# Two early loads issued by another engine, and a last tile made and stored in two halves

### What is the reference?

```python
h = rmsnorm(hidden_states, ln1_w)          # x * rsqrt(mean(x*x) + eps) * w
zxbcdt = h @ w_in.T                        # the first weights belong to this product
...
h = silu(gate) * up                        # feed-forward, ternary weights
out = oct_ternary_linear(hp, w_down)       # the last product
x = _layernorm(x + out)                    # over 512 features, no weight
```

### What does the change do?

ScalarE instead of SyncE issues the load of the first norm's weight row and of the first half of the first weights, before its first sum of squares. SyncE goes on with the second half of these weights and the other x tiles directly behind x tiles 0 and 1. In the last product, tile 7 is made in two halves of 256 columns, each with its own 22 matmuls, in banks 7 and 0. VectorE adds and takes statistics of each half, aggregates both, normalizes each half and lets SyncE store each one (two stores of 128 KB in place of one of 256 KB). A small buffer holds the two halves' statistics.

```diff
-        sb("line_fill", [P, 8])
+        bn_last = sb("bn_last", [P, 2, 6])
+        sb("line_fill", [P, 24])
...
             for n in range(2):
                 sync.dma_start(xr[:, n, :], x_rows[tile(n), :]).then_inc(x_first[n], 16)
-            sync.dma_start(ln_row[:, 0, :], ln_rows[:, 0, :]).then_inc(ln_in[0], 16)
-
-            sync.dma_start(wraw[:, 0, 0:D], w_stream[0, :, 0:D]).then_inc(w0_in, 16)
             sync.dma_start(wraw[:, 0, D:], w_stream[0, :, D:]).then_inc(w_in[0], 16)
             load_x(1)
...
-            for n in range(TILES):
+            for n in range(TILES - 1):
                 sync.wait_ge(y_rows, n + 1)
                 sync.dma_start(out[tile(n), :], xr[:, n, :]).then_inc(y_out, 16)
-            sync.wait_ge(y_out, 16 * TILES)
+            for q in range(2):
+                cols = slice(q * D // 2, (q + 1) * D // 2)
+                sync.wait_ge(y_rows, TILES + q)
+                sync.dma_start(out[tile(TILES - 1), cols], xr[:, TILES - 1, cols]).then_inc(y_out, 16)
+            sync.wait_ge(y_out, 16 * (TILES + 1))
...
+            act.dma_start(ln_row[:, 0, :], ln_rows[:, 0, :]).then_inc(ln_in[0], 16)
+            act.dma_start(wraw[:, 0, 0:D], w_stream[0, :, 0:D]).then_inc(w0_in, 16)
             mean_square1(0)
             mean_square1(1)
...
-                for m in range(OM):
-                    pe.matmul(ps[4 + i % 4][:, :].rearrange("p (k d) -> p k d", k=OCT), FH[:, m, tile(i)],
-                              DN[:, :, m, :], start=m == 0, stop=False)
-                    mm = pe.matmul(ps[4 + i % 4][:, :].rearrange("p (k d) -> p k d", k=OCT), FL[:, m, tile(i)],
-                                   DN[:, :, m, :], start=False, stop=m == OM - 1)
-                mm.then_inc(facc_ps, 1)
+                parts = 2 if i == TILES - 1 else 1
+                for q in range(parts):
+                    lo, hi = OCT * q // parts, OCT * (q + 1) // parts
+                    bank = ps[(4 + i % 4, 0)[q]][:, 0:OD * (hi - lo)].rearrange("p (k d) -> p k d", k=hi - lo)
+                    for m in range(OM):
+                        pe.matmul(bank, FH[:, m, tile(i)], DN[:, lo:hi, m, :], start=m == 0, stop=False)
+                        mm = pe.matmul(bank, FL[:, m, tile(i)], DN[:, lo:hi, m, :], start=False, stop=m == OM - 1)
+                    mm.then_inc(facc_ps, 1)
...
-            for i in range(TILES):
+            for i in range(TILES - 1):
                 dve.wait_ge(facc_ps, i + 1)
...
+            i = TILES - 1
+            for q in range(2):
+                cols = slice(q * D // 2, (q + 1) * D // 2)
+                dve.wait_ge(facc_ps, i + 1 + q)
+                link(dve.scalar_tensor_tensor(out=xr[:, i, cols], in0=ps[(7, 0)[q]][:, 0:D // 2], scalar=oscale[:, 2:3],
+                                              in1=xr[:, i, cols], op0=ALU.mult, op1=ALU.add))
+                link(dve.bn_stats(bn_last[:, q, :], xr[:, i, cols]))
+            link(dve.bn_aggr(mv[:, i % 2, :], bn_last[:, :, :]))
+            dve.tensor_scalar(veps[:, i % 2, :], mv[:, i % 2, 1:2], EPS, None, ALU.add).then_inc(var_ready[1], 1)
+            dve.wait_ge(rln_ready[1], i + 1)
+            for q in range(2):
+                cols = slice(q * D // 2, (q + 1) * D // 2)
+                dve.tensor_scalar(xr[:, i, cols], xr[:, i, cols], mv[:, i % 2, 0:1], rln[:, i % 2, 0:1],
+                                  ALU.subtract, ALU.mult).then_inc(y_rows, 1)
```

### What did one profiled run look like?

The page is one execution under the profiler, slowest core; times in us unless marked ns, Lnnn a source line. Parts: engine busy times, 40 slices in busy tenths (PEclk is TensorE's granted clock), DMA queues, the critical chain, the costliest instruction groups (busy, mean ns, idle before and its releaser), DMA issues.

```text
span 503.3 us, 6048 instructions
## 1 busy us (share of the span) xinstructions
PE 488.8 (97%) x2229; PEld 395.3 (79%) x2229; DVE 222.4 (44%) x356; ACT 156.5 (31%) x251; POOL 181.8 (36%) x178
## 2 busy tenths in 40 slices
PE   8999999999899999999999999999999999999995
PEld 7878767676678888888888888888788888888884
DVE  3787997689871111111111154222776221212453
ACT  6558655233322221302212152222113433331000
POOL 4424789679640211303122131111223343433010
PEclk9989999999999999999999999999999999999999
DMA  8320243000003534223252324320000000000111
GB/s 294 129 77 9 66 158 116 0 1 1 1 0 115 147 82 129 72 74 90 67 151 59 106 69 126 102 86 10 1 1 0 1 0 1 0 1 1 64 42 63
DMA packets 32470, 31.63 MB, mean 63 GB/s; under 512 B 15552, under 2 KB 25792, under 8 KB 32448
## 3 DMA queue, kind: packets, MB, share of 16 engines
q1 hardware_dynamic: 32448, 31.34, 20.3%
HBM read 27.06 MB, written 4.26 MB: 62 GB/s over the span
## 4 chain that ended last, share of the span: by engine, by line
PE 81%; DVE 6%; issue 4%; POOL 4%; ACT 2%; DMA 1%; SPq 0%; POOLq 0%; DVEq 0%; ACTq 0%
PE ps L769 18%; PE ps L771 18%; PE ps L770 18%; PE ps L1044 8%; PE ps L1043 8%; PE ps L1075 3%; PE ps L1073 3%; DVE xn L1089 1%; POOL RH L421 1%; DVE yg L1243 1%; DMA xr<-x_rows 1%; PE ps L777 1%; POOL RL L423 1%; DVE AL L1316 1%; DVE S L1230 1%
## 5 line engine op out<-in xcount | busy, mean ns | idle before, releaser
L769 PE MATMUL ps<-AH,WH 128*128 128x512 f32 (+1 forms) x320 | 123.4, 386 | 0.5 <-DVE AL L297 0.5
L770 PE MATMUL ps<-AL,WH 128*128 128x512 f32 (+1 forms) x320 | 122.0, 381 | 0.0
L771 PE MATMUL ps<-AH,WL 128*128 128x512 f32 (+1 forms) x320 | 121.9, 381 | 0.0
L513 POOL TENSOR_TENSOR WL<-wraw,WH 128x1024 fp32r<-128x1024 f32 x18 | 43.2, 2400 | 150.9 <-ACT WH L688 117.9
L1288 DVE TENSOR_TENSOR hraw<-gbuf,ps 128x512 f32 (+1 forms) x28 | 19.3, 688 | 121.0 <-PE ps L771 121.0
L769 PEld LDWEIGHTS ps<-AH,WH 128*128 128x128 f32 x320 | 60.8, 190 | 13.0 <-issue 1.1
L770 PEld LDWEIGHTS ps<-AL,WH 128*128 128x128 f32 x320 | 60.7, 190 | 11.5 <-issue 0.2
L1043 PE MATMUL ps<-AH,GU 128*128 128x512 f32 (+1 forms) x184 | 69.7, 382 | 0.0
L771 PEld LDWEIGHTS ps<-AH,WL 128*128 128x128 f32 x320 | 60.7, 190 | 11.4
L1044 PE MATMUL ps<-AL,GU 128*128 128x512 f32 (+1 forms) x184 | 69.3, 380 | 0.0
L522 POOL TENSOR_TENSOR FL<-gbuf,FH 128x512 fp32r<-128x512 f32 x22 | 28.5, 1294 | 50.2 <-ACT FH L750 50.2
(11 more groups left out here) (148 smaller groups left out, 691.4 us busy)
## 6 DMA issues: line engine op xcount, KB each, us to landing
wraw<-w_stream SPq DMA_DIRECT2D x25, 512.0 KB, 3.7
GU<-gu_table SPq DMA_DIRECT2D x64, 88.0 KB, 3.3
out<-xr SPq DMA_DIRECT2D x8, 256.0 KB, 2.0
xr<-x_rows SPq DMA_DIRECT2D x3, 512.0 KB, 6.9
oraw<-oct_raw SPq DMA_DIRECT2D x1, 1056.0 KB, 10.0
wraw<-w_out SPq DMA_DIRECT2D x2, 512.0 KB, 3.5
DN<-dn_table SPq DMA_DIRECT2D x32, 32.0 KB, 2.0
gu_table<-tpos SPq DMA_DIRECT2D x2, 352.0 KB, 3.2
```

The lines of the kernel that those rows point to most:

```text
L513: pool.tensor_tensor(WL[:, slot, :], wraw[:, slot, :], f(WH[:, slot, :]), ALU.subtract).then_inc(w_lo, 1)
L769: pe.matmul(out_ap, sH, mH, start=start, stop=False)
L770: pe.matmul(out_ap, sH, mL, start=False, stop=False)
L771: return pe.matmul(out_ap, sL, mH, start=False, stop=stop)
```

### How long did it take before?

| what | number |
|---|---|
| median of 3 runs | 504.06 us |
| the profiled execution's own time | 505.32 us |
| its span in the trace | 503.3 us |
| mean granted TensorE clock | 0.996 |
| TensorE busy | 488.8 us (97%) |
| VectorE busy | 222.4 us (44%) |
| start interval of the last product's 512-column matmuls | 0.23 us, 22 to a tile |
| DMA traffic from 3 to 17 us | about 400 GB/s at its highest |
| a store of the output, 256 KB, issue to landing | 2.0 us |

### What was expected?

The prediction took TensorE, busy 97% of the span, to set the pace, with waits at each end. About -0.5 us at the end and +0.3 us at the start made -0.2 us: 503.8 us, no change, range 502.8 to 505.2 us.

### Did it help?

New time over old: 1.0029, so close to no change.

| what | before | after |
|---|---|---|
| median, 21 runs each | 503.8 us | 505.9 us |
| lowest and highest | 502.36, 506.96 | 503.98, 507.41 |
| ratio, 95% interval | 1 | 1.0029 (1.0016 to 1.0043) |
| span of the profiled execution | 503.3 us | 503.0 us |
| mean granted clock of the profiled execution | 0.996 | 1.000 |

The kernel became slower by 0.3%, which is 1.5 us by the ratio (the medians differ by 2.1 us). The spans of the two profiled executions say the opposite. They are single executions, and the 21 executions of either kernel spread over 4.6 and 3.4 us, so the two traces are compared stage by stage and not by their ends.

A forecast was written before the change was run, and what follows sets the result against it.

The forecast's parts named there:

- Within 1%: Whole kernel: the time stays within 1% of the time before, chance 0.95; faster by over 1% 0.02, slower 0.03.
- the sign: Whole kernel: start and end together -0.2 us, slightly faster, called no change at 503.8 us.
- +0.3 us for the start: Start: delay by the moved loads, less at most 0.1 us from earlier x tile loads, counted as +0.3 us.
- -0.5 us for the end: Last tile in two halves: shorter sum, statistics and store, less costs of narrower matmuls and normalization, about -0.5 us.
- that term: Start: weight row and first weights, 512 KB, travel beside the first two x tiles; may cost 0.2 to 0.8 us.
- My strongest way to slower: Start: added loads share transfer engines evenly with both x tiles, which land 1.3 us later; 505.0 us; no chance given.
- the earlier loads of the next x tiles: Start: issued about 0.9 us earlier, but ScalarE can't use them before 9.08 us; at most 0.1 us gained directly.
- 44 narrow matmuls: Last tile: 44 matmuls of 256 columns cost 0.3 us more than 22 of 512.
- addition and statistics of the second half: End: only the second half's remain, 0.75 + 0.69 falls to about 0.72 us, a gain near 0.7 us.
- normalizing in two steps: End: two steps of about 0.3 us, so the last store is issued perhaps 0.1 us later.
- the last store: End: the last store carries 128 KB, a gain of about 0.2 us.

### Why was the prediction wrong?

The prediction was 503.8 us, no change, and 502.8 to 505.2 us; the time is 505.9 us, 0.3% slower. Within 1% was right, the sign was not. It added +0.3 us for the start and -0.5 us for the end. The traces show +0.8 us, and -0.1 us or nothing, and the measured +1.5 us holds 0.7 to 0.8 us more that had no term.

**The main cause is at the start.** ScalarE's two loads, 512 KB, travel beside the first two x tiles and delay them, and ScalarE, whose sums of squares the first norm needs, waits for these tiles: with only that part of the change the ratio is 1.0024 (1.0006 to 1.0041), with only the halves at the end 1.0003 (0.9986 to 1.002). The first sum of squares begins at 4.3 to 4.6 us in every profile with both loads moved, and at 3.3 to 3.6 us with SyncE issuing all; with ScalarE's loads held back until both squares were done it was 3.37 us although everything else was as early as in the changed kernel. At the end of the start stage, ScalarE's first dtT step, three profiles with the start as before stand at 29.24, 29.74 and 29.35 us, three with both loads moved (and 17 and 10 transposes of the constant on TensorE, as before) at 30.36, 30.27 and 30.03 us: means of 29.44 and 30.22 us, 0.8 us late. Executions in which the clock hardly fell say the same: with only the start changed, the two with a mean granted clock of 0.999 or more took 504.8 us on average, the nine of the kernel before on that chip 503.9.

**The step of the prediction that failed first was the size of that term.** It allowed 0.2 to 0.8 us for it and counted +0.3 for the start as a whole; the profiles show 0.8 us. The x tiles share the transfer engines about evenly with ScalarE's loads: from 3 to 4 us SyncE's queue moved 0.40 MB before; after, it moved 0.20 MB and ScalarE's 0.17. And over the first two microseconds of traffic less moved in all, 531 KB against 652. Tile 0's sum slips by 1.0 us or more (3.58 to 4.61 and 4.72) whether one or two loads lie in the other queue, and tile 1's sum slips by 1.6 us (4.40 to 5.98), by the second load. The Trainium skill, page "DMA: Bandwidth & Descriptors", section "Queues, rings and completion order", says that each transfer engine goes round-robin between the queue rows that have work; the trace agrees, with 0.20 and 0.17 MB from the two queues in that microsecond, and since tile 0's sum began at 4.72 us with 256 KB in ScalarE's queue and at 4.61 us with 512 KB. My strongest way to slower described just this (the tiles 1.3 us late, 505.0 us); I had given it too little weight in the likeliest case.

**That the earlier loads of the next x tiles bring nothing** was right. They were issued at 2.18 us instead of 3.13, and ScalarE took them at 10.27 us, behind its own work on the transposed second tile (9.78), without waiting for them. What was on the chain of waits before, 6.02 us of transfer that landed at 9.15 us, was level with ScalarE's own work, which ended at 9.08. That was partly luck: in two other profiles with the start as before, ScalarE did wait for these tiles, 0.85 and 0.32 us, so there an earlier issue would bring something.

**The end was mis-sized too.** I counted -0.5 us; it is -0.1 us at most: from VectorE's addition of tile 6, the last but one, to the end of the span it takes 10.4 to 10.5 us in every profile with halves and 10.5 to 10.6 us in every one without (10.47 and 10.54 in the two compared). Term by term: 44 narrow matmuls cost 0.35 us where I had 0.3 (5.34 against 4.99 us between the additions); addition and statistics of the second half gave 0.53 where I had 0.72, as 256 columns take 0.48 and 0.43 us against 0.75 and 0.69 for 512, so a fixed part stays; aggregating two halves costs 0.03; normalizing in two steps costs 0.18 where I had 0.1 (0.73 against 0.55); and the last store gave 0.1 where I had 0.2 (2.36 against 2.46 us from the end of the normalization to the end of the span). 0.35 - 0.53 + 0.03 + 0.18 - 0.10 = -0.07. Even that doesn't reach the total: from the MLP's first gate activation (148 us) to the end it takes 354.9 us with and without halves, because the kernels with halves are 0.1 us longer in between, which no run explains. With the halves alone the ratio was 1.0003.

**Start and end make +0.7 to 0.8 us; the measured difference is +1.5 us.** What the rest is stays open; two things in the mixer can make it, and both are shown in size but not in frequency. The first is a tie. In the mixer's chunk loop, near 109 us, VectorE's scaling of rows and a GpSimd multiply begin within 0.06 us of each other. In some profiles VectorE's step takes 0.74 us, in others 1.88 us, and the stage is 1.0 us longer then. It went either way in kernels with the late start, and whether the shift of the start changes how often is not shown. With a wait on GpSimd that lets VectorE go first in both kernels, their means are 504.16 and 504.63 us: +0.5 us, uncertain by 0.4. That would fit if the tie were the rest, but the kernel before was not faster with the tie decided (ratio 1.0004), and with the wait its clock was lower.

The second is the granted clock. In the profiled execution of the kernel before it was 0.50 between 36 and 38 us while TensorE was busy, which made that stage 1.5 us longer (119.20 against 117.74 us) and its span longer than the changed kernel's. The 21 executions of either kernel fall into two groups about 2 us apart: before, 14 at 502.4 to 504.1 us and 7 at 505.2 to 507.0; after, 10 at 504.0 to 505.2 and 11 at 505.9 to 507.4. Within either group the changed kernel is 1.0 to 1.2 us slower (averages 503.5 and 504.7, 505.5 and 506.5); the other 0.4 us is that more of its executions lie in the slower one, 11 against 7, which can be chance. A fall near 36 us is the only thing in the traces about as large as the distance of the groups.

With only the weight row issued by ScalarE the ratios were 0.9993 and, with the halves, 0.9992. That doesn't acquit the start: without the halves its stage ended 0.7 us late, and among executions with a mean clock of 0.999 or more that kernel was 0.8 us slower than the kernel before (504.07 and 503.29 us, four each); it was the other executions of the kernel before that were slow on that chip. With the halves the start was 0.4 us late and the profile has the tie won.

On such ties the Trainium skill, page "SBUF — State Buffer", section "Who interferes with whom", says that a VectorE instruction with two inputs from SBUF and a GpSimd instruction that reads SBUF use a shared port, which is an exclusive lock, and that issue order decides who blocks. The trace agrees that one blocks fully: 1.88 us is 0.74 us plus a whole GpSimd step of 1.28 us, less 0.14 us. The recorded order doesn't decide it: VectorE's record starts first in both outcomes, by 0.05 and 0.06 us, while GpSimd's step before still runs.

**How often the clock falls** was not settled. Over the executions its mean was 0.995 in the changed kernel and 0.996 in the kernel before. That mean is a poor measure of what falls cost: in every profile the clock also falls somewhere between 499 us and the end, behind TensorE's last matmul, where it costs nothing, and in three it fell between 8 and 13 us, where the start stage ended no later for it (dtT at 30.27 us with such a fall, 30.36 without). I thought that TensorE's longer idle time at the start brought the falls. With still more idle time (8 and 2 transposes in place of 17 and 10) the mean was 0.999 and the ratio 1.0007, so longer idle time by itself is not the cause; with less idle time (24 transposes in place of 17, and 2 between the first two tiles) it was 0.997. That the moved loads bring more falls the executions do suggest: a mean below 0.996 stands in 13 of 21 executions of the changed kernel and 9 of 12 with only its start changed, against 27 of 92 of the kernel before (on four chips) and 3 of 12 with the halves alone. Why, and how many of them lie where they cost time, stays open.

### What carries over to other kernels?

A second issuing queue doesn't bring a load earlier for free: what it carried here took about half the rate from the load that the first step waits for, so issue behind that load whatever is needed later. A split of the last tile shortens only what is proportional to its width; here most of the gain went into narrower matmuls, fixed parts of instructions and a second normalization. Where a change moves everything behind it by some tenths of a microsecond, look for ties between VectorE and GpSimd further down before the total is explained by the change, look at several traces, and compare executions with the same granted clock.

### What was not expected of the hardware?

- Two engines that come to the same point 0.06 us apart are served in either order: the same VectorE instruction took 0.74 or 1.88 us with the neighbours' start times equal to 0.01 us.
- Four transposes took 0.66 us behind an idle time of 0.30 us, and 1.11 us behind one of 1.47 us, at the same recorded granted clock of 1.00. In another profile they took 0.66 us behind 1.82 us as well, so the idle time alone doesn't set it.
- The granted clock fell to 1.2 GHz for about 3.5 us at a few places that came back from profile to profile: between 35 and 41 us in four of the ten full profiles, with TensorE busy all the time, and between 8 and 13 us in three (with only ScalarE's two loads moved a mean of 0.58 between 9 and 12 us, where TensorE was busy with transposes of the constant). The first lengthened its stage by about 1.5 us. With the second, ScalarE's dtT step, the end of the start stage, came at 30.27 us, no later than the 30.36 us of the changed kernel, whose clock stayed at 1.00.
- How often the mean clock of an execution lay below 0.996 depended on the start, and not in one direction of idle time: 13 of 21 with 17 and 10 transposes of the constant on TensorE, none of 12 with 24, 2 and 10, and none of 12 with 8 and 2. No run explains it.
